# A linear-attention kernel on eight cores: where level 0 and level 6 of the pairwise decay are scaled, which engine makes query times key, and a new order of every engine's work

## The chip, the cores and the metric

The kernel runs on all eight cores of one Trainium2 chip. Each core takes one sequence of 1024 tokens and 128 channels, so no core waits for another. The metric is the device time in microseconds of the slowest core. A core has TensorE (matrix products into PSUM), VectorE, ScalarE, GpSimd and a queue for transfers, each of which works through its own list of instructions in order; semaphores tie them together.

## The reference, cut to what matters

The second layer's attention takes nearly all of the time. For each of 8 heads ("items" in the kernel) it computes, over 1024 tokens:

```python
q, k, v = (short_conv(x @ W.T, w) for W, w in ...)          # 4 taps, silu
g = -exp(A_log) * softplus(x @ Wfa.T @ Wfb.T + dt_bias)     # log decay, per token and channel
def step(S, ...):
    S = S * exp(g_t)[..., None]
    delta = b_t * (v_t - k_t @ S)
    S = S + k_t[..., None] * delta
    o = q_t @ S
out = rmsnorm(o) * o_norm_w * sigmoid(gate)  ;  out @ Wo.T
```

Around it stand a first layer and a mixture of 4 small experts (`gelu(x @ W1 + b1) @ W2`, one chosen per token), whose products of 512 columns fill TensorE at the start and at the end.

## The kernel before, in words

The tokens of an item are cut in 8 chunks of 128. Inside a chunk, the products key by key and query by key need the decay between every pair of tokens. It is built in seven **levels**: at level l, blocks of 2^l tokens are paired; the product `L` takes the keys of the first half of each pair as weights and keys and queries of the second half as the moving side (`kq` holds both, so one product serves both). After the product GpSimd scales the second halves in `kq` by the decay ahead of them and the first halves in `ks` by the decay behind (lines 1075 and 1078), and makes the decays of the next level (`dec`, line 1083; at the last level `etot`).

The steps have short names, which stand in tables of strings, one for each engine. `Pa Pk Pq Pv Pg` are the five projections of an item into PSUM (`wide`, two banks, for all but `Pg`; 4 products of 512 columns each). `Ba Ue Ul E F` make the decay `al` out of `Pa`: ScalarE takes the absolute value and the positive part, an exponential and a logarithm, and a rounding term `aw`; VectorE's `E` is three sums over 1024 columns (lines 871 to 877). `T01` to `T23` are the taps of the convolutions on VectorE, which read `wide`. `D` and `Dq` are keys and queries times decay into `kq`; `Sq` on VectorE is query times key (line 903), whose sums `M0` and `M2` make on TensorE; `M3` on VectorE turns them into the norms, `M4` shifts them, and `J` on GpSimd spreads them. `X` and `G` with the number of a level are the products that invert the chunk's matrix, `Y` the transposes between, `V` and `K` transposes of values and keys. `C0d C0s C1r C1d C1s ...` is the chain that carries the state from chunk to chunk: `r` reads the state (TensorE, then a subtraction on VectorE), `d` is the corrected value (TensorE, then a copy on ScalarE), `s` the new state (TensorE, then a sum on VectorE). `O N R W` are output, norm, gate and output projection. In the experts' part, `u` and `d` are the up and down products and `l` the logits.

The order is written out by hand. `FILL` starts item 0 beside the first half of the experts; `TURN` runs seven times, for items 0 to 6: a step with `-` belongs to the item before, one with `+` to the item after, so one turn carries item i-1, inverts item i and prepares item i+1; `LAST` handles item 7 beside the second half of the experts. `z0` waits for the experts' weights, which are loaded late into buffers that the items no longer use. On TensorE `mm` (line 395) records all products and `turn_chunks` (line 400) the transposes, so in the rows one tells products apart by their tiles.

## Time and profile before

| what | value |
|---|---|
| three runs, median (range) | 622.17 us (621.1 to 637.9) |
| the profiled execution: time, span of its slowest core | 616.54 us, 614.7 us |
| spans of the eight cores | 610.9 to 614.7 us |
| TensorE busy in the span | 520.6 us, 85% |
| VectorE, ScalarE, GpSimd busy | 67%, 60%, 49% |
| shares of the chain that ended last | TensorE 52%, VectorE 11%, ScalarE 11% |

The busy share is an average over stages. The start lasts to about 145 us, the seven turns to about 506 us, the last stage to the end. A busy TensorE is not TensorE at its peak: the records of consecutive products overlap, and each one lasts longer than it keeps the next from starting. The granted clock stands beside it: 1.00 is 2.4 GHz, 0.50 is 1.2 GHz.

### The profile page before, as it was taken

Reading aid. Unit: us, or ns where it says so; the run is one execution under the profiler, and the core shown is the slowest. Engines: PE = TensorE matmul, PEld = TensorE weight load, DVE = VectorE, ACT = ScalarE, POOL = GpSimd, SP = SyncE. Lnnn points to the kernel's source line nnn. Section 1 sums busy time; section 2 is a strip of 40 time slices with the busy share of each in tenths; the row PEclk is TensorE's granted clock in tenths of the full one; section 3 lists DMA queues with packets and bytes.
Section 4 is the critical chain, followed back from the end, with each engine's and each line's share of the span. In section 5 each row is a group of like instructions: output and inputs, shape, how many; then the busy total and the mean of one; then the engine's idle time right before and its main releaser. Section 6 shows DMA issues by size and latency. Waiting matters only on the chain.

```text
span 614.7 us, 21735 instructions; the slowest of 8 cores (610.9 to 614.7 us)
## 1 busy us (share of the span) xinstructions
PE 520.6 (85%) x9459; PEld 341.2 (56%) x9459; DVE 409.9 (67%) x667; ACT 369.9 (60%) x630; POOL 302.0 (49%) x333
## 2 busy tenths in 40 slices
PE   1676567996589899899899989989998986999995
PEld 0333224443367576576666667657666764866552
DVE  6876932576696769768778876976877783324227
ACT  3126367894664765766667577576756743337544
POOL 0000002009767658857866865885685675632001
PEclk9999698997698899989989989998988995579998
DMA  8800000000000000000000000000000004000000
GB/s 238 284 0 1 1 0 1 1 0 3 3 4 3 2 3 4 2 3 4 3 4 3 3 3 4 3 2 3 4 3 2 3 3 156 4 3 1 0 2 34
DMA packets 5374, 12.28 MB, mean 20 GB/s; under 512 B 480, under 2 KB 2592, under 8 KB 4896
## 3 DMA queue, kind: packets, MB, share of 16 engines
q1 hardware_dynamic: 5280, 10.89, 5.6%
q8 instruction: 75, 1.23, 0.8%
q14 instruction: 19, 0.16, 0.1%
HBM read 10.37 MB, written 0.52 MB: 18 GB/s over the span
## 4 chain that ended last, share of the span: by engine, by line
PE 52%; DVE 11%; ACT 11%; issue 9%; POOL 1%; DVEq 0%; ACTq 0%; SPq 0%; POOLq 0%
PE bank L395 39%; PE wide L395 11%; PE bank L400 2%; DVE aw L871 1%; DVE al L874 1%; ACT aw L766 1%; ACT at L690 1%; DVE st L998 1%; ACT L683 1%; DVE ks L888 1%; ACT at L758 1%; DVE gm L958 1%; ACT dl L796 1%; ACT osb L803 1%; ACT cq L779 1%
## 5 line engine op out<-in xcount | busy, mean ns | idle before, releaser
L1075 POOL TENSOR_TENSOR kq<-kq,dec 128x512 f32<-128x512 f32 x96 | 115.0, 1198 | 69.0 <-PE bank L395 66.7
L395 PE MATMUL wide<-xn,packs 128*128 128x512 f32 x128 | 69.2, 667 | 4.8 <-SPq L109 3.6
L395 PE MATMUL bank<-kq,ks 128*32 128x32 f32 (+2 forms) x2944 | 67.2, 213 | 6.4 <-POOL ks L1078 5.4
L395 PEld LDWEIGHTS bank<-kq,ks 128*32 128x32 f32 (+1 forms) x2944 | 55.5, 123 | 24.7 <-issue 10.8
L1078 POOL TENSOR_TENSOR ks<-ks,dec 128x256 f32<-128x256 f32 x96 | 65.0, 678 | 0.0
L1063 POOL TENSOR_TENSOR o<-o,q 128x512 f32<-128x512 f32 x16 | 22.5, 1404 | 79.4 <-ACT o L801 79.4
L796 ACT ACTIVATE dl<-bank 128x128 f32<-128x128 f32 x64 | 17.8, 278 | 72.0 <-PE bank L395 71.9
L1075 POOL TENSOR_TENSOR kq<-kq,al 128x512 f32<-128x512 f32 x16 | 26.3, 1646 | 55.5 <-PE bank L395 55.5
L395 PEld LDWEIGHTS bank<-gm,akk 32*32 32x32 f32 (+1 forms) x2432 | 40.0, 120 | 17.7 <-issue 10.5
L395 PE MATMUL bank<-gm,akk 32*32 32x16 f32 (+2 forms) x2432 | 45.5, 194 | 2.6 <-issue 2.2
L998 DVE SCALAR_TENSOR_TENSOR st<-st,etot,bank 128x128 f32<-128x128 f32 x48 | 16.6, 347 | 45.7 <-PE bank L395 45.6
L395 PEld LDWEIGHTS bank<-xb,gmc 32*32 32x32 f32 (+1 forms) x2304 | 30.4, 114 | 18.9 <-issue 9.8
L395 PEld LDWEIGHTS wide<-xn,packs 128*128 128x128 f32 x128 | 25.6, 221 | 26.2 <-issue 19.8
L991 DVE TENSOR_TENSOR rt<-vs,bank 128x128 f32<-128x128 f32 x56 | 16.1, 287 | 35.8 <-PE bank L395 35.8
L395 PE MATMUL bank<-st,kq 128*128 128x128 f32 x112 | 28.7, 342 | 11.0 <-DVE st L998 9.9
L395 PE MATMUL bank<-xb,gmc 32*32 32x16 f32 (+1 forms) x2304 | 34.8, 189 | 3.6 <-issue 1.8
L395 PE MATMUL bank<-dl,kst 128*128 128x128 f32 x112 | 29.5, 350 | 8.5 <-ACT dl L796 8.5
L1035 POOL MEMSET akk<- 128x1024 f32 x1 | 1.0, 951 | 71.1 <-POOLq L1146 71.1
L888 DVE SCALAR_TENSOR_TENSOR cq<-wide,packs,cq 128x1023 f32<-128x1023 f32 (+2 forms) x24 | 30.4, 1268 | 6.9 <-ACT cq L710 6.6
L888 DVE SCALAR_TENSOR_TENSOR cv<-wide,packs,cv 128x1023 f32<-128x1023 f32 (+2 forms) x24 | 30.7, 1277 | 3.8 <-ACT cv L710 3.7
L395 PE MATMUL bank<-rt,gmt 128*128 128x128 f32 x112 | 29.8, 353 | 3.3 <-DVE rt L991 3.2
L395 PEld LDWEIGHTS bank<-st,kq 128*128 128x128 f32 x112 | 19.3, 207 | 23.5 <-DVE st L998 17.8
(268 smaller groups left out, 1274.4 us busy)
## 6 DMA issues: line engine op xcount, KB each, us to landing
packs<-in_packs SPq DMA_DIRECT2D x1, 2104.0 KB, 17.0
z_wab<-in_wab SPq DMA_DIRECT2D x1, 1152.0 KB, 10.8
kst<-in_w SPq DMA_DIRECT2D x1, 1024.0 KB, 15.2
vs<-in_w SPq DMA_DIRECT2D x1, 1024.0 KB, 15.8
z_x_tok<-in_x SPq DMA_DIRECT2D x2, 256.0 KB, 4.8
z_x_chan<-in_x_t SPq DMA_DIRECT2D x1, 512.0 KB, 8.3
at<-in_w SPq DMA_DIRECT2D x1, 512.0 KB, 6.5
cq<-in_w SPq DMA_DIRECT2D x1, 512.0 KB, 7.4
```

What stands on the lines that cost most here:

```text
L395: return nc.tensor.matmul(out, lhsT, rhs, start=start, stop=stop, **tile)
L400: last = nc.tensor.transpose(chunk(out, g), chunk(src, 4 * half + g), ident)
L683: act.preload_act_table_set("natural_log_exp_and_others")
L690: A(at[:], wide[:], ACT.Abs, bias=z).then_inc(absz, 1)
L758: A(at[:], at[:], ACT.Exp, scale=-1.0).then_inc(texp, 1)
L796: A(dl[:, c, :], b_c[:, 0:P], ACT.Copy).then_inc(dcopy, 1)
L888: V.scalar_tensor_tensor(dst, src, w, dst, ALU.mult, ALU.add).then_inc(conv, 1)
L991: V.tensor_tensor(rt[:], chunk(vs[:, p, :], c), b_c[:, 0:P], ALU.subtract).then_inc(rsub, 1)
L998: V.scalar_tensor_tensor(st[:, c + 1, :], st[:, c, :], etot[:, c:c + 1], b_c[:, 0:P], ALU.mult, ALU.add).then_inc(snew, 1)
L1063: G.tensor_tensor(o2[:, cols(half)], o2[:, cols(half)], q2[:, p, cols(half)], ALU.add).then_inc(oq2, 1)
L1075: G.tensor_tensor(x, x, ahead[:, part].unsqueeze(1).unsqueeze(3).to_broadcast([P, 2, n // 2, h]), ALU.mult).then_inc(lup, 1)
L1078: G.tensor_tensor(x, x, each(behind[:, part], h), ALU.mult).then_inc(lup, 1)
```

## The change

1. **Level 0 without its scaling pass.** GpSimd makes the product of each pair of neighbouring decays first (step `A`, semaphore `paired`). `D` and `Dq` put the keys and queries of the first tokens times `al`, and of the second tokens times the pair's product, in `kq`: two instructions of 512 columns each instead of one of 1024. GpSimd scales the first tokens in `ks` before level 0's product, which reads keys and queries from `ks` and `cq`, so that it is now two products of 16 columns in the place of one of 32. GpSimd's passes over `kq` at level 0 are gone.
2. **Level 6 on ScalarE** (steps `Da`, `Db`): 8 pieces of `kq` (two times 64 columns) and 8 of `ks` (64 columns), each multiplied by a column of decays. GpSimd keeps only `etot`.
3. **`Sq` moves to GpSimd**, between the output's sums and the scaling of level 0.
4. **Softplus and gate from PSUM.** The rounding term is written into `wide` and the first two sums of `E` read and write there; `Pk`, which overwrites `wide`, waits for `E` (`splus`) instead of for `Ba` (`evac`). ScalarE's copy of the output to `osb` is gone: VectorE's step `O` multiplies the gate with the output straight out of PSUM, and `R` has one product instead of two.
5. **New orders** for all four engines in all three tables.

```diff
@@ orders, steady turn (TURN) and last stage (LAST), TensorE
-    "pe": """L1a -C0d -C0s L1b -C1r +Pa -C1d Va -C1s -C2r X1 -C2d L2a -C2s -C3r +Pk G1 -C3d L2b L3a -C3s -C4r
-        -C4d -C4s L3b -C5r X2 -C5d Vb -C5s +Pq -C6r L4a -C6d G2 -C6s L4b -C7r L5a -C7d X3 Pg -Oa -Ob
-        G3 +Pv L5b X4 L6a G4 L6b -Na X5 -Nb G5 +M0 +L0a +M2 +L0b -Wa -Wb X6 Ka Kb G6 +M4""".split(),
+    "pe": """-C0d L1a L1b -C0s +Pa -C1r -C1d -C1s Va -C2r -C2d X1 L2a L2b -C2s -C3r L3a Vb L3b -C3d G1 -C3s +Pk
+        -C4r -C4d X2 -C4s L4a L4b -C5r G2 -C5d -C5s +Pq -C6r X3 -C6d L5a -C6s L5b -C7r -C7d G3 Pg
+        -Oa -Ob +Pv X4 L6a L6b -Na G4 -Nb X5 +M0 +M2 -Wa G5 +M4 -Wb X6 Ka Kb G6 +L0a +L0b""".split(),
...
+    "pe": """L1a L1b -C0d -C0s -C1r Va -C1d X1 L2a -C1s L2b G1 -C2r -C2d Vb -C2s L3a -C3r X2 -C3d L3b L4a -C3s G2
+        -C4r L4b -C4d X3 z0 -C4s u16 -C5r G3 -C5d L5a L5b u17 -C5s d16 -C6r u18 X4 -C6d d17 -C6s u19
...
@@ the other engines, steady turn
+    "act": """-C0d Sv e5 H L1 -C1d +Ba +Ue -C2d +Ul Va X1 L2 L3 -C3d +Pk -C4d X2 +F h6 -C5d +Sk Vb -C6d L4 +Pq X3
+        -C7d +Z L5 Pg -Oa +Sq e7 +Pv X4 -Ob Da L6a -Na -Nb h8 X5 L6b +Q Db X6 Ka Kb G6""".split(),
+    "dve": """G0 -C0s Y0 -C1r -C1s L0 -C2r L1 -C2s -C3r +E -C3s G1 L2 Y1 -C4r +T01 -C4s +T02 -C5r +T03 -C5s G2
+        -C6r L3 Y2 -C6s L4 -C7r +T11 +T12 +T13 G3 L5 +D Y3 -Oa +T21 -Ob +T22 G4 +T23 -Ra L6a Y4 +M3
+        -Rb L6b G5 +M4 -Wa Y5 -Wb Eg +Dq Eq""".split(),
+    "pool": """L1a L1b L2a L2b L3a L3b L4a L4b L5a +A L5b -Oa -Ob L6b +Sq +L0a +L0b +J""".split(),
@@ the load of the last experts' weights
             sp.wait_ge(qqd, upto(qqd, ITEMS - 1))
+            sp.wait_ge(lprod, upto(lprod, ITEMS - 1, 2))
@@ TensorE
                         if j == 1:
-                            pe.wait_ge(evac, upto(evac, i))
+                            pe.wait_ge(splus, upto(splus, i))
...
+                        if l == 0:
+
+                            for x, src in enumerate((ks[:, p, :], cq[:])):
+                                for n, q in enumerate(EIGHTHS):
+                                    v = x * 256 + c * 32 + n % 2 * 16
+                                    last = mm(b_l[0][q, v:v + 16], ks[:, p, c * P + q.start:c * P + q.stop],
+                                              second(src, 0)[:, c * 64 + 16 * n:c * 64 + 16 * n + 16, 0],
+                                              tile_position=(0, q.start))
@@ ScalarE
+                if s[0] == "D":
+                    half = other(s)
+                    act.wait_ge(lprod, upto(lprod, i, 2 * LEVELS - 1 + half))
+                    act.wait_ge(lup, upto(lup, i, 5 * LEVELS - 8))
+                    lo = T - 2 * (T >> (LEVELS - 1))
+                    for c in range(4 * half, 4 * half + 4):
+                        ahead, behind = dec[:, lo + 2 * c:lo + 2 * c + 1], dec[:, lo + 2 * c + 1:lo + 2 * c + 2]
+                        x = kq[:, p, :, c * P + 64:(c + 1) * P]
+                        A(x, x, ACT.Copy, scale=ahead).then_inc(lsix, 1)
+                        x = ks[:, p, c * P:c * P + 64]
+                        A(x, x, ACT.Copy, scale=behind).then_inc(lsix, 1)
...
-                    A(aw[:], at[:], ACT.Identity, bias=1.0).then_inc(wround, 1)
+                    act.wait_ge(evac, upto(evac, i))
+                    A(wide[:], at[:], ACT.Identity, bias=1.0).then_inc(wround, 1)
...
-                    act.wait_ge(wo, upto(wo, i - 1))
-                    A(osb[:, cols(half)], b_o[half][:], ACT.Copy).then_inc(ocopy, 1)
@@ VectorE
-                    V.scalar_tensor_tensor(aw[:], aw[:], 1.0, at[:], ALU.subtract, ALU.subtract).then_inc(wcorr, 1)
+                    V.scalar_tensor_tensor(wide[:], wide[:], 1.0, at[:], ALU.subtract, ALU.subtract).then_inc(wcorr, 1)
...
-                    V.tensor_tensor(al[:], al[:], aw[:], ALU.subtract).then_inc(splus, 1)
+                    V.tensor_tensor(wide[:], al[:], wide[:], ALU.subtract).then_inc(splus, 1)
...
-                    V.tensor_tensor(al[:], al[:], ar[:], ALU.add).then_inc(splus, 1)
+                    V.tensor_tensor(al[:], wide[:], ar[:], ALU.add).then_inc(splus, 1)
...
-                    V.tensor_tensor(kq[:, p, 0, :], ks[:, p, :], al[:], ALU.mult).then_inc(kqd, 1)
+                    dve.wait_ge(paired, upto(paired, i))
+                    for x, decay in ((first, first(al[:], 0)[:, :, 0]), (second, dec[:, 0:HALF])):
+                        V.tensor_tensor(x(kq[:, p, 0, :], 0)[:, :, 0], x(ks[:, p, :], 0)[:, :, 0], decay,
+                                        ALU.mult).then_inc(kqd, 1)
...
+                if s[0] == "O":
+                    half = other(s)
+                    dve.wait_ge(osq, upto(osq, i, half + 1))
+                    dve.wait_ge(gact, upto(gact, i))
+                    dve.wait_ge(wo, upto(wo, i - 1))
+                    V.scalar_tensor_tensor(osb[:, cols(half)], gt[:, p, cols(half)], 1.0, b_o[half][:],
+                                           ALU.add, ALU.mult).then_inc(ogated, 1)
@@ GpSimd
+                if s == "Sq":
+                    pool.wait_ge(silu, upto(silu, i, 2))
+                    pool.wait_ge(splus, upto(splus, i))
+                    pool.wait_ge(sums, upto(sums, i - 1))
+                    G.tensor_tensor(ar[:], cq[:], ks[:, p, :], ALU.mult).then_inc(qk, 1)
...
+                if s == "A":
+
+                    pool.wait_ge(adone, upto(adone, i))
+                    pool.wait_ge(kqd, upto(kqd, i - 1))
+                    pool.wait_ge(qqd, upto(qqd, i - 1))
+                    d = al.rearrange("p (n two) -> p n two", two=2)
+                    G.tensor_tensor(dec[:, 0:HALF], d[:, :, 0], d[:, :, 1], ALU.mult).then_inc(paired, 1)
+                if s in ("L0a", "L0b"):
+                    half = level(s)[1]
+                    pool.wait_ge(sqr, upto(sqr, i, 1))
+                    pool.wait_ge(qk, upto(qk, i))
+                    pool.wait_ge(kqd, upto(kqd, i))
+                    x = first(ks[:, p, cols(half)], 0)[:, :, 0]
+                    G.tensor_tensor(x, x, second(al[:, cols(half)], 0)[:, :, 0], ALU.mult).then_inc(lup, 1)
```

**TensorE, a steady turn, from the projection `Pa` to the projection `Pk`.** Both are a row `wide<-xn,packs`; `st,kq`, `rt,gmt`, `dl,kst` are the steps `r`, `d`, `s` of the chain of chunks, `gm,akk` an `X`, `xb,gmc` a `G`, `kq,ks` a level, `square,cv` the transposes of the values. Before, from `Pa` to `Pk`:

```order
L395 MATMUL wide<-xn,packs 128x512 x2
L395 MATMUL bank<-rt,gmt 128x128
L400 MATMUL bank<-square,cv 128x128 x4
L395 MATMUL bank<-dl,kst 128x128
L395 MATMUL bank<-st,kq 128x128
L395 MATMUL bank<-gm,akk 32x16 x32
L395 MATMUL bank<-rt,gmt 128x128
L395 MATMUL bank<-kq,ks 32x2x16 x16
L395 MATMUL bank<-dl,kst 128x128
L395 MATMUL bank<-st,kq 128x128
L395 MATMUL wide<-xn,packs 128x512 x2
```

Now the last twelve rows up to `Pk`; `Pa` stands seventeen rows above `Pk`:

```order
L399 MATMUL bank<-rt,gmt 128x128
L399 MATMUL bank<-gm,akk 32x16 x32
L399 MATMUL bank<-kq,ks 32x2x16 x32
L399 MATMUL bank<-dl,kst 128x128
L399 MATMUL bank<-st,kq 128x128
L399 MATMUL bank<-kq,ks 32x2x16 x16
L404 MATMUL bank<-square,cv 128x128 x4
L399 MATMUL bank<-kq,ks 32x2x16 x16
L399 MATMUL bank<-rt,gmt 128x128
L399 MATMUL bank<-xb,gmc 32x16 x32
L399 MATMUL bank<-dl,kst 128x128
L399 MATMUL wide<-xn,packs 128x512 x2
```

`Pk` has moved behind the whole of chunk 3, and levels 2 and 3 have moved ahead of it.

**GpSimd, the end of a steady turn.** `o2<-o2,q2` are the output's two sums; `kq<-kq,al`, `ks<-ks,al` are level 0. Before:

```order
L1083 TENSOR_TENSOR dec<-dec 128x16
L1075 TENSOR_TENSOR kq<-kq,dec 128x2x4x64
L1078 TENSOR_TENSOR ks<-ks,dec 128x4x64
L1075 TENSOR_TENSOR kq<-kq,dec 128x2x4x64
L1078 TENSOR_TENSOR ks<-ks,dec 128x4x64
L1083 TENSOR_TENSOR etot<-dec 128x8
L1075 TENSOR_TENSOR kq<-kq,al 128x2x256
L1078 TENSOR_TENSOR ks<-ks,al 128x256
L1075 TENSOR_TENSOR kq<-kq,al 128x2x256
L1078 TENSOR_TENSOR ks<-ks,al 128x256
L1083 TENSOR_TENSOR dec<-al 128x512
L1052 TENSOR_TENSOR mg<-masks,gam2 128x256
```

Now:

```order
L1140 TENSOR_TENSOR dec<-dec 128x16
L1102 TENSOR_TENSOR o2<-o2,q2 128x512 x2
L1128 TENSOR_TENSOR etot<-dec 128x8
L1086 TENSOR_TENSOR ar<-cq,ks 128x1024
L1116 TENSOR_TENSOR ks<-ks,al 128x256 x2
L1091 TENSOR_TENSOR mg<-masks,gam2 128x256
```

The four passes of level 6 and the two passes over `kq` at level 0 have left; `ar<-cq,ks`, which is `Sq`, has come in behind the output's sums.

**TensorE, the last stage, the first products of the experts.** `wide<-xn,at` is an up product. Now the first two stand here; before, the first one stood behind the last chunk's `rt,gmt` of item 6, directly ahead of the gate's projection `Pg`:

```order
L399 MATMUL bank<-dl,kst 128x128
L399 MATMUL wide<-xn,at 128x512
L399 MATMUL bank<-st,kq 128x128
L399 MATMUL bank<-xb,gmc 32x16 x32
L399 MATMUL bank<-rt,gmt 128x128
L399 MATMUL bank<-kq,ks 64x2x32 x16
L399 MATMUL wide<-xn,at 128x512
L399 MATMUL bank<-dl,kst 128x128
L399 MATMUL wide<-cv,cq 128x512
```

The first up product has moved from behind chunk 7 to behind chunk 4, and two down products and four up products now stand between the chunks of item 6.

## Rows read from the trace of the kernel before

**Rows 1.** Chain of waits, start and duration of `Ba`'s first pass in four turns.

```profile
249.46 1.11 ACT at L690
300.80 1.11 ACT at L690
403.52 1.11 ACT at L690
458.00 1.11 ACT at L690
```

**Rows 2.** Stretches: length, busy us of each engine (instructions), granted clock, transfers.

```profile
300.80:352.30 51.50, 47.81 (x1147) 34.19 (x1144) 40.32 (x67) 35.28 (x63) 37.21 (x41) 0.97 0.01 3
403.50:458.00 54.50, 49.60 (x1147) 35.31 (x1145) 41.30 (x67) 35.34 (x64) 38.06 (x43) 0.94 0.01 3
458.00:514.00 56.00, 49.53 (x1147) 35.54 (x1145) 41.07 (x69) 33.07 (x61) 38.34 (x43) 0.91 0.09 28
514.00:560.00 46.00, 42.16 (x873) 31.47 (x872) 11.70 (x26) 23.33 (x46) 19.52 (x26) 0.66 0.06 24
```

**Rows 3.** Order of time, TensorE: start, us, tiles, [idle before it].

```profile
305.34 1.88 PE L395 MATMUL wide<-xn,packs 128*128 128x512 f32 x4
307.15 0.73 PE L395 MATMUL bank<-xb,gmc 32*32 32x16 f32 x64
...
310.08 0.49 PE L395 MATMUL bank<-st,kq 128*128 128x128 f32 x2 [0.67 <-DVE st L998]
...
312.22 0.46 PE L395 MATMUL bank<-kq,ks 128*32 128x32 f32 x32
312.73 0.49 PE L395 MATMUL bank<-st,kq 128*128 128x128 f32 x2
...
315.99 2.23 PE L395 MATMUL wide<-xn,packs 128*128 128x512 f32 x4
```

**Rows 4.** Order of time, the same turn, ScalarE, VectorE and GpSimd.

```profile
304.86 1.06 ACT L766 ACTIVATE aw<-at 128x1024 f32<-128x1024 f32 x1
...
305.95 1.23 DVE L871 SCALAR_TENSOR_TENSOR aw<-aw,at 128x1024 f32<-128x1024 f32 x1
...
308.54 1.22 DVE L877 TENSOR_TENSOR al<-al,ar 128x1024 f32<-128x1024 f32 x1
...
313.98 1.27 DVE L888 SCALAR_TENSOR_TENSOR ks<-wide,packs,ks 128x1021 f32<-128x1021 f32 x1
...
308.81 1.97 POOL L1075 TENSOR_TENSOR kq<-kq,dec 128x512 f32<-128x512 f32 x1 [2.73 <-PE bank L395]
...
311.84 1.11 POOL L1075 TENSOR_TENSOR kq<-kq,dec 128x512 f32<-128x512 f32 x1
```

**Rows 5.** Stretch within that turn in which the clock is low.

```profile
313.70:316.20 2.50, 2.50 (x43) 2.43 (x36) 2.50 (x5) 1.91 (x4) 1.77 (x3) 0.50 0.03 7
```

**Rows 6.** Groups of instructions: count, busy us and mean ns, idle before.

```profile
L1063 POOL TENSOR_TENSOR o<-o,q 128x512 f32<-128x512 f32 x16 | 22.5, 1404 | 79.4 <-ACT o L801 79.4
...
L748 ACT ACTIVATE vs<-bank,small 128x128 f32<-128x128 f32 x64 | 18.2, 379 | 0.7 <-PE bank L400 0.7
...
L1083 POOL TENSOR_TENSOR etot<-dec 128x8 f32<-128x8 f32 x8 | 13.6, 1695 | 0.0
...
L903 DVE TENSOR_TENSOR ar<-cq,ks 128x1024 f32<-128x1024 f32 x8 | 9.7, 1215 | 2.3 <-ACT cq L779 2.3
...
L803 ACT ACTIVATE osb<-bank 128x512 f32<-128x512 f32 x16 | 9.5, 593 | 0.0
...
L755 ACT ACTIVATE small<-small 128x8 f32<-128x8 f32 x8 | 1.7, 209 | 0.2
```

**Rows 7.** Order of time, TensorE in the last stage.

```profile
506.25 0.46 PE L395 MATMUL bank<-vs,gmt 128*128 128x128 f32 x2 [0.44 <-issue]
...
521.93 0.80 PE L395 MATMUL bank<-dl,kst 128*128 128x128 f32 x2 [1.90 <-ACT dl L796]
...
541.50 1.92 PE L395 MATMUL wide<-xn,at 128*128 128x512 f32 x2
```

109 lines of the change are left out of this document (55 added, 54 removed).

## The prediction, on record before the change was timed

> **What bounds the kernel now.** I first read the chain of waits by its times: `Ba`'s first pass comes every 51.3 us in turns 1 to 4 (51.34 from 249.46 to 300.80, 51.36 a turn from 300.80 to 403.52) and once after 54.5 [rows 1]. Seven such turns are 58% of the span of 614.7. Then the stretches: in a turn of 51.5 TensorE is busy 47.8, VectorE 40.3, GpSimd 37.2, ScalarE 35.3 [rows 2]. So no other engine is a bound by its load; TensorE's own queue is, with the waits that stand in it. Third, the order of time shows what a wait there is. One chunk of the carried chain, left to itself, takes 2.65 us from one `st,kq` to the next (310.08 to 312.73) [rows 3]: three times TensorE, one each of VectorE and ScalarE. Each of the three products keeps TensorE about 0.2 and is followed by about 0.65 in which the next of the chain can't start; what the order puts there is free, and where it puts nothing TensorE idles ([0.67] ahead of 310.08). Last, the clock: 1.2 GHz for about 3 us in each turn (0.03 of 51.5 at half speed), between `Pk` (305.34) and `Pq` (315.99), where only thin products stand [rows 3, 5]; TensorE is busy all through that stretch, so the low clock costs there. The turn of 54.5 has 0.94 instead of 0.97, one more such piece [rows 2]. In the last stage the clock stays at 1.2 GHz until the experts' wide products begin at 541.50 [rows 7]; it is 0.66 over 514 to 560 [rows 2].
>
> **The change, part by part.**
> *TensorE.* Level 0 before: 32 records of 32 columns each half, 0.4 us (312.22 [rows 3]). Now 64 of 16 columns; 64 of 16 columns take 0.7 in a `G` (307.15 [rows 3]). That is 0.3 times two halves, +0.6 a turn, nothing below since all of it is TensorE's own time.
> *ScalarE.* 16 scalings of 128 and 64 columns. With a column for scale, 128 columns out of PSUM take 0.379; 8 columns 0.209 [rows 6]; so 16 of them cost between 3.3 and 6.1. I take 3.9, nearer the low end, because records in a row overlap. Two copies to `osb` of 0.59 leave, -1.2. Net +2.7 on 35.3: 38 of 51, hidden, except that `Da` stands ahead of `L6a` and `-Na`. The Trainium skill (ScalarE: Activation LUTs, What ACT_TABLE_LOAD costs) gives 186 ns, 93 for a pointer operand and 0.833 a column, with 93 overlapped, which would be an estimate of 4.3 us for the 16; for 128 columns it gives 0.386, and the trace's 0.379 agrees.
> *VectorE.* -1.2 for `Sq` [rows 6], `D` and `Dq` as two halves each +0.3, `O` and `R` together as before. 39.4 of 51, not a bound.
> *GpSimd.* Away: level 6's four passes (1.1 each over `kq` as in [rows 4], about 0.6 over `ks` with half the columns, 3.4) and two over `kq` at level 0 (at least 1.1 each). In: `Sq`, twice the columns of `o<-o,q` at 1.404 [rows 6], so at most 2.8, at least the 1.2 that VectorE needed; I take 2.5. Load at most 34. `etot` has 8 columns and took 1.7 on average [rows 6]; I give it 0.2 now, since its neighbour on VectorE is a tap out of PSUM. The three sums of `E` leave GpSimd's way likewise: level 2's pass took 1.97 beside one and 1.11 alone [rows 4]. That is 0.9 on GpSimd, and TensorE waits there for level 2 in the new order.
> *The wait of `Pk`.* Before, `Pk` started 4.5 us behind `Ba` (300.80 to 305.34 [rows 1, 3]). Now it waits for `E`. I walk the new order from `-C0d` at 0, with the durations above. `C0s` 1.2, `Pa` 1.4 to 3.1, then `C1r C1d C1s` with nothing between them, to 4.9: 1.3 idle. On ScalarE `Ba` stands behind the copy of `C1d` and starts at 4.7. From there to the end of the rounding term it is 300.80 to 305.92, 5.1 [rows 1, 4], so 9.9; `E` begins behind chunk 3's subtraction at 10.3 and takes 305.95 to 309.76, 3.8 [rows 4]: `Pk` at 14.1. TensorE itself comes there at 13.8, after 0.7 idle ahead of each of `L3a` and `L3b`, which wait for GpSimd's 1.1 and 0.6 at level 2, and 0.7 ahead of `L3a` behind `C3r`. So the new wait costs only 0.3 itself; behind it stand `C4r` and all the rest. `Pq` needs `Pk`'s 1.8, a pass of 1.1 and three taps of 1.27 [rows 4] with the chain's sums between: 21.7, 7.6 behind `Pk` (before 10.65 [rows 3], for `Pk` stood earlier). `Pg` 28.5, `Pv` 33.8. Its evacuation, then the square of `Ob`, GpSimd's sum, `etot` and `Sq` end at 41.7; `M0` comes at 42.0, so `Sq` is just hidden. If GpSimd is 1 us later, `M2` is, and with it `M3`, `M4` and `Wb`. `M4` at 46.2, `K` at 48.8, the end of `L0b` at 52.9.
> A turn without any low clock is then 52.9, against 51.3 with one piece of it: +1.6. What is taken away from the other engines was hidden, and the lengthened stretch `Pa` to `Pk` and the unfilled chunk 1 are on the path. Six turns carry a chain (turn 0 has none): +9.6. The start and turn 0: the later `J` and longer wait of `Pk`, between 0 and 2, I take +1.
> *The last stage.* It took 108.5 from 506.25 to the end [rows 7]. The first expert product now stands behind chunk 4 instead of 7. Walked the same way: `u16` at 17 us instead of 35, `Pg` at 31, the second carry begins at 50, its 24 expert products of 0.86 (half of `Pk`, less the change of tile) and 22 of 0.2 take 25.5, output and tail 17: 92. The clock is low until the wide products come, say to 25 instead of 40; TensorE is busy some 12 us of them, which double and partly fill waits: +5. The norm's logarithm `H` now stands first in ScalarE's queue, ahead of `C0d`, with its table loads (before ahead of `C3d`, where TensorE idled 1.90 at 521.93 [rows 7]): the same or 1 more, in the 92. So 97, -11.5. The weights' load waits for one product more, under 1 us, and `z0` comes 15 us in; hidden.
> *Sum.* 9.6 + 1 - 11.5 = -1: 616 for the profiled execution (616.54). The median of the three runs lies 5.6 above that execution; -1 on 622.2 is 621, and I say **620**.
>
> **Rivals.**
> *A, the clock falls more often (slower).* In the profile it fell after 9 us of thin products between two wide ones. Now `Pa` to `Pk` leaves 11 us, emptier (1.8 us of TensorE's time in the first 3.5), and `Pk` to `Pq` leaves 6. The point that decides: a second piece of 1.2 GHz in the turn. Its price is the turn of 54.5 less 51.3, 3.2 [rows 1], less what idles there already, so 2 in six turns: 620 + 12 = 632; with GpSimd's `Sq` late too, 640. Against it: waits at `L3a` and `L3b` absorb a part. The Trainium skill (TensorE: Matmul & The Clock Gate, Why this matters for your kernels) advises against gaps between bursts of products, since the clock drops behind them; by that rule the three bare steps of chunk 1 speak against this order. Here rows 5 agree that thin work was enough for a fall.
> *B, the orders hold the clock (faster).* If no stretch falls to 1.2 GHz in the turns and the waits at `L3` are shorter than walked (GpSimd undisturbed), a turn is 50.5 instead of 52.9: six times -2.4 is -14, 606; with the last stage out of its low clock at once another -5, 600. For it: work that was behind `Pk` has moved ahead of it, so the second half of the turn is shorter. Against: the chain of `E` has lost nothing of its 12.7 us.
> *C, nothing comes in the last stage.* The experts' ScalarE passes and the table loads between gelu and exponential bind there instead, and the stage stays at 106: 629.
>
> **Numbers.** A run of this kernel can tell about 2% (12.4 us) from no change. My forecast 0.42; A 0.27; B 0.23; C 0.08, of which half lies beyond 2%. Below 609.7: B and the low end of mine, 0.27. Above 634.6: most of A, a little of C and of my high end, 0.25. Between: 0.48. The range takes B's upper half and A's lower three quarters: 601 to 638.
>
> **What would show it.** Right: `Ba`'s first pass every 52 to 54 us; TensorE's record before `Pk` released by VectorE's last sum of `E`; two gaps of 0.5 to 0.7 ahead of the products `kq,ks` of level 3; a last stage of 95 to 100 us with the clock back at 2.4 GHz within 25 us. Wrong: a turn under 51 (B); granted clock under 0.95 in the middle turns (A); `M2` waiting for GpSimd (then `Sq` is on the path); a last stage over 104 (C).

## The result and the profile after

The changed kernel takes **660.4 us** (median of 4 runs, 655.5 to 663.5); the kernel before, run beside it on the same chip, 626.0. The ratio of the undisturbed runs is 1.052, 95% interval 1.032 to 1.072: slower. (Ratios compare undisturbed runs alone, medians take in all, so the two can differ by a little.) The forecast was 620, range 601 to 638. The profiled execution took 658.3 us with a span of 656.4 on core 3; in the kernel before it was 616.5 with 614.7 on core 4.

Where the 41.7 us between the two spans are, from the starts of `Ba`'s first pass (L708 after, L690 before) and of the last stage's first `vs,gmt` product:

| part | before, core 4 | after, core 3 | difference | mean of the eight cores, before and after | forecast |
|---|---|---|---|---|---|
| start to the first `Ba` | 98.8 | 100.6 | +1.8 | 99.5, 100.5: +1.0 | +1, with turn 0 |
| seven turns, first to last `Ba` | 359.2 | 403.0 | +43.8 | 358.4, 395.5: +37.1 | +9.6 |
| last `Ba` to the last stage | 48.2 | 54.2 | +6.0 | 48.3, 53.0: +4.7 | in the turns |
| last stage | 108.5 | 98.6 | -9.9 | 106.2, 100.2: -6.0 | -11.5 |

The two cores flatter the last stage: core 4 has the longest of the kernel before (103.9 to 108.5), core 3 the shortest of the changed one (98.6 to 102.6). Over all cores it gains 6 us, half of what was forecast, and the turns lose over 40. In them TensorE has more to do, and ScalarE has, too (35.3 us a turn before, 38.3 after); VectorE and GpSimd have less. The sections of the page on busy time, on the span in 40 slices and on the costliest groups, after (to be read beside [rows 2, 6]):

```profile
span 656.4 us, 22956 instructions; the slowest of 8 cores (644.8 to 656.4 us)
PE 549.9 (84%) x9971; PEld 357.4 (54%) x9971; DVE 393.5 (60%) x675; ACT 398.7 (61%) x745; POOL 248.8 (38%) x293
PE   1684769977788899899988979998897899899995
PEclk9998799996876699679869997997898699579999
L399 PE MATMUL wide<-xn,packs 128*128 128x512 f32 x128 | 83.0, 785 | 2.8 <-DVE ks L916 2.7
L399 PE MATMUL bank<-kq,ks 128*32 128x32 f32 (+2 forms) x2432 | 60.0, 224 | 15.8 <-issue 13.2
```

GpSimd and VectorE are relieved as planned (38% and 60%), ScalarE is at 61%: all hidden. The wide products take 785 ns on average instead of the 667 ns of the page before, with the same columns: more of them ran at the lower clock. And the small products of the levels now have 13.2 us of idle time that is put down to "issue": TensorE waited for nothing that the profile shows.

Both are seen in the order of time. A turn of core 3 at three stretches, then of core 0 two whole turns (columns: stretch, its length, busy time and instructions of TensorE, weight load, VectorE, ScalarE, GpSimd, then the granted clock, DMA share, GB/s):

```profile
core 3: us, PE busy (x) PEld busy (x) DVE busy (x) ACT busy (x) POOL busy (x), PEclk, DMA share, GB/s
329.60:333.60 4.00, 2.96 (x105) 2.28 (x106) 1.86 (x4) 4.00 (x6) 0.00 (x0) 1.00 0.02 4
333.60:344.60 11.00, 10.34 (x197) 6.66 (x189) 6.17 (x10) 3.80 (x11) 7.48 (x10) 0.54 0.02 4
344.60:386.00 41.40, 38.04 (x924) 26.94 (x924) 30.35 (x54) 30.53 (x62) 21.40 (x24) 1.00 0.01 3
...
core 0: us, PE busy (x) PEld busy (x) DVE busy (x) ACT busy (x) POOL busy (x), PEclk, DMA share, GB/s
267.94:321.78 53.84, 47.49 (x1208) 33.52 (x1208) 38.40 (x67) 38.30 (x77) 29.87 (x35) 1.00 0.01 3
321.78:378.68 56.90, 51.62 (x1208) 36.05 (x1208) 38.41 (x67) 38.31 (x77) 28.92 (x34) 0.91 0.01 3
```

For about 11 us of the turn TensorE runs at 1.2 GHz (0.54 is nearly all of it at half), where the kernel before had one piece of some 3 us a turn [rows 5]. And core 0 shows the same instructions in 53.84 us when the clock holds and in 56.90 when it doesn't. The cores run one program, but their clocks fall at different times, so the cores of one run are a comparison of their own. Over all cores and turns 2 to 6 (40 turns), length against the inverse of the granted clock gives a line: 57.3 us at the mean of 0.916, 34.5 us for a unit of the inverse, 54.2 us at full clock. The clock's part of the mean turn is 3.1 us by this line; the one turn with the full clock, 53.84, makes it 3.5.

The turn with the full clock can be laid beside the walk of the prediction (TensorE on core 0, whole turn; start, us, engine, line, group, idle time before and its releaser in brackets; `Ba` starts at 267.94, 4.7 in the walk):

```profile
273.45 0.55 PE L399 MATMUL bank<-kq,ks 128*32 128x32 f32 x32 [0.37 <-POOL ks L1137]
275.19 0.46 PE L399 MATMUL bank<-kq,ks 128*32 128x32 f32 x32 [0.38 <-POOL ks L1137]
277.19 1.98 PE L399 MATMUL wide<-xn,packs 128*128 128x512 f32 x4
283.99 0.72 PE L399 MATMUL bank<-xb,gmc 32*32 32x16 f32 x64 [1.49 <-issue]
285.82 1.88 PE L399 MATMUL wide<-xn,packs 128*128 128x512 f32 x4
297.90 1.88 PE L399 MATMUL wide<-xn,packs 128*128 128x512 f32 x4
306.08 0.64 PE L399 MATMUL wide<-at,square 128*32 128x256 f32 x8
315.88 0.46 PE L399 MATMUL bank<-vs,gmt 128*128 128x128 f32 x2
317.89 0.46 PE L399 MATMUL bank<-kq,ks 128*32 128x32 f32 x30 [1.08 <-issue]
```

`Pk` starts 9.25 us behind `Ba` (walk 9.4), `Pq` 17.9 (17.0, and a stall of 1.49 stands ahead of it), `Pv` 30.0 (29.1), `M0` 38.1 (37.3), the next turn 47.9 (48.2). The walk holds to there within 0.9 us. VectorE's last sum of `E` stands in the same turn as

```profile
275.91 1.23 DVE L905 TENSOR_TENSOR al<-wide,ar 128x1024 f32<-128x1024 f32 x1
```

It ends at 277.14 and `Pk` starts at 277.19, without idle time before it: the new wait is just covered. At the end of the turn comes a second stall, 1.08, between level 1's small products, and the turn closes at 53.84. What the walk had no term for is the word issue, and what it set to nothing is the clock.

The transfers of the trace say what issue is. One of the longest stalls of core 3 within the turns is this (first TensorE's row, then all that the transfer queues moved from 388.5 to 392.2):

```profile
391.98 0.25 PE L399 MATMUL bank<-kq,ks 128*32 128x32 f32 x2 [2.18 <-issue]
...
q8 instruction: 1, 0.02, 2.3%
```

The one packet, 16 KB of instructions, runs from 389.06 to 390.42, and TensorE goes on 1.56 us after its end. It is nearly always so. On the eight cores, between the second `Ba` and the last, TensorE has 98 stalls named issue of over 0.4 us; 88 of them end 1.3 to 1.65 us after the end of a packet of that queue, where a moment taken at random has such a packet in 6 cases of 100. So most of these stalls are waits for the next instructions. The queue brings some nine packets a turn for TensorE's 2416 products and weight loads; an estimate, if all are for TensorE, is 260 of them in a packet. 64 small products with their weight loads pass in 0.7 us, so a packet's worth of them would pass in 1.4 us, where the packet ahead of a stall takes about 1.3 us itself and 1.3 to 1.65 more until TensorE goes on.

### The profile page after: what moved, and what is told of

Its sections match the earlier page's. It is cut to its first block, busy times and chain, and to the rows that moved or that the text cites. A ratio compares the mean times of both kernels' runs of the same rounds, so it can differ in the third digit from the quotient of the medians.

```text
span 656.4 us, 22956 instructions; the slowest of 8 cores (644.8 to 656.4 us)
## 1 busy us (share of the span) xinstructions
PE 549.9 (84%) x9971; PEld 357.4 (54%) x9971; DVE 393.5 (60%) x675; ACT 398.7 (61%) x745; POOL 248.8 (38%) x293
## 4 chain that ended last, share of the span: by engine, by line
PE 57%; ACT 14%; issue 7%; DVE 6%; POOL 1%; ACTq 0%; DVEq 0%; POOLq 0%
PE bank L399 40%; PE wide L399 15%; PE bank L404 2%; ACT L703 2%; ACT kq L755 1%; ACT o L839 1%; DVE rt L1021 1%; ACT ks L757 1%; ACT o L841 1%; DVE ks L916 1%; ACT L669 1%; ACT xb L762 1%; ACT cv L729 1%; DVE aqc L973 1%; ACT kq L669 1%
## 5 line engine op out<-in xcount | busy, mean ns | idle before, releaser
L1134 POOL TENSOR_TENSOR kq<-kq,dec 128x512 f32<-128x512 f32 x80 | 91.0, 1138 | 148.4 <-PE bank L399 147.9
L399 PE MATMUL wide<-xn,packs 128*128 128x512 f32 x128 | 83.0, 785 | 2.8 <-DVE ks L916 2.7
L399 PE MATMUL bank<-kq,ks 128*32 128x32 f32 (+2 forms) x2432 | 60.0, 224 | 15.8 <-issue 13.2
L399 PEld LDWEIGHTS bank<-kq,ks 128*32 128x32 f32 (+1 forms) x2432 | 49.9, 132 | 24.5 <-issue 16.1
L1102 POOL TENSOR_TENSOR o<-o,q 128x512 f32<-128x512 f32 x16 | 21.2, 1324 | 90.3 <-ACT o L831 90.3
L1137 POOL TENSOR_TENSOR ks<-ks,dec 128x256 f32<-128x256 f32 x80 | 52.9, 661 | 0.0
L399 PEld LDWEIGHTS wide<-xn,packs 128*128 128x128 f32 x128 | 29.7, 253 | 29.3 <-issue 24.9
L399 PE MATMUL bank<-xb,gmc 32*32 32x16 f32 (+1 forms) x2304 | 37.1, 194 | 7.4 <-issue 6.4
L916 DVE SCALAR_TENSOR_TENSOR ks<-wide,packs,ks 128x1023 f32<-128x1023 f32 (+2 forms) x24 | 30.7, 1279 | 11.9 <-ACT ks L729 11.7
L399 PEld LDWEIGHTS bank<-st,kq 128*128 128x128 f32 x112 | 23.0, 229 | 25.8 <-issue 13.7
L399 PEld LDWEIGHTS bank<-rt,gmt 128*128 128x128 f32 x112 | 19.5, 213 | 19.9 <-DVE rt L1021 17.8
```

The source lines that it names most:

```text
L399: return nc.tensor.matmul(out, lhsT, rhs, start=start, stop=stop, **tile)
L916: V.scalar_tensor_tensor(dst, src, w, dst, ALU.mult, ALU.add).then_inc(conv, 1)
L1102: G.tensor_tensor(o2[:, cols(half)], o2[:, cols(half)], q2[:, p, cols(half)], ALU.add).then_inc(oq2, 1)
L1134: G.tensor_tensor(x, x, ahead[:, part].unsqueeze(1).unsqueeze(3).to_broadcast([P, 2, n // 2, h]), ALU.mult).then_inc(lup, 1)
L1137: G.tensor_tensor(x, x, each(behind[:, part], h), ALU.mult).then_inc(lup, 1)
```

## The experiments

Theories: **T1**, the clock: between `Pa` and `Pk` TensorE has thin work and falls to 1.2 GHz for long. **T2**, the stalls named issue, where small products stand side by side. **T3**, the new steps themselves. **T4**, `Pk`'s wait for `E`. **T5**, formed later: the order of the turns. "Mean turn" below is over all cores and turns 2 to 6 of the profiled run; the kernel before has 52.1 at clock 0.96, the changed one 57.3 at 0.916. Times are medians of all runs. A ratio compares with the kernel before run beside it, whose medians were 618 to 632.

**Fillers in the bare gaps.**

```diff
-    "pe": """-C0d L1a L1b -C0s +Pa -C1r -C1d -C1s Va -C2r -C2d X1 ...
+    "pe": """-C0d L1a L1b -C0s +Pa -C1r i0 -C1d i0 -C1s Va -C2r i0 -C2d X1 ...
...
+                if s[0] == "i":
+                    pe.wait_ge(xcopy, upto(xcopy, i, int(s[1])))
+                    mm(b_inv[:, 256:512], ones_mean, xn[:, 0:256])
```

> The changed kernel with seven extra products of 128x256 on TensorE in each turn, one in each bare gap of the state chain (chunks 1, 2, 3, 4, 5 and 7), into an unused half of the bank of the inverse; nothing reads them. They cost about 7 x 0.1 us a turn where they fall outside a gap. Theory T1 (the thin stretch from Pa to Pk lets the clock fall for about 10 us a turn, and this is most of the 7 us a turn by which the forecast missed): the 1.2 GHz stretch after Pa shrinks to 3 us or goes, the mean granted clock of the middle turns rises from 0.89 to 0.95 or more, a turn falls from 58.4 to 52 to 55 us, the kernel to 625 to 640. Theory T2 (instruction supply to TensorE stands still where many small products stand together, 2.2 us a turn): the clock may rise, but the stalls stay, and a turn keeps 56 us or more; kernel 645 to 660. Theory T3 (the new steps themselves cost the turn): nothing changes, or +0.7 us a turn, 660 to 665.

Measured: 666.6, at least 659.1, mean turn 57.0 at 0.927, by the time no better than the changed kernel. The last turn before the last stage now holds the full clock on 7 of 8 cores and takes 52.0 to 52.5 us, but the other turns keep their 56 to 60. One filler (chunk 7) has to wait for a copy, `xb`, 9.2 us in all. TensorE's waits show that the stalls stay:

```profile
PE bank L399 <- issue: 21.4, 16, 2.2
PE bank L399 <- ACT xb L766: 9.2, 6, 2.5
```

So filling gaps alone is no cure. T1 in its simple form is weakened.

**The sums back in SBUF**, the new order kept.

```diff
-                    A(wide[:], at[:], ACT.Identity, bias=1.0).then_inc(wround, 1)
+                    A(aw[:], at[:], ACT.Identity, bias=1.0).then_inc(wround, 1)
...
-                            pe.wait_ge(splus, upto(splus, i))
+                            pe.wait_ge(evac, upto(evac, i))
```

> The changed kernel with one part undone: the rounding term and the sums of softplus are kept in SBUF again, so that Pk waits only for the copies that empty its two banks, and not for E; the order is that of the change. T4 (the wait of Pk for E is on the path): Pk starts up to 2 us earlier, a turn is 1 to 2 us shorter, kernel 648 to 655. T1, T2 and T3: TensorE comes to Pk later than E ends (13.8 us against 10.3 after the turn's start), so nothing changes: 655 to 664.

> A second look at the same kernel as the run before it, as a base for its profile: within 1% of it under every theory.

Measured: 667.8 and, run again, 671.1; mean turn 59.2 and 58.9. No theory had it slower than the changed kernel. GpSimd's groups (core 3 of each; first the changed kernel, then this one) show that its passes take longer on average:

```profile
L1134 POOL TENSOR_TENSOR kq<-kq,dec 128x512 f32<-128x512 f32 x80 | 91.0, 1138 | 148.4 <-PE bank L399 147.9
L1137 POOL TENSOR_TENSOR ks<-ks,dec 128x256 f32<-128x256 f32 x80 | 52.9, 661 | 0.0
```

```profile
L1134 POOL TENSOR_TENSOR kq<-kq,dec 128x512 f32<-128x512 f32 x80 | 98.4, 1230 | 126.1 <-PE bank L399 125.4
L1137 POOL TENSOR_TENSOR ks<-ks,dec 128x256 f32<-128x256 f32 x80 | 61.1, 764 | 0.0
...
PE bank L399 <- POOL ks L1137: 13.1, 9, 2.7
```

The averages hide what happens. In one turn of this kernel (core 3) VectorE's sums of `E`, now in SBUF, run from 274.01 to 278.47, and GpSimd's passes beside and behind them are

```profile
273.29 1.15 POOL L1134 TENSOR_TENSOR kq<-kq,dec 128x512 f32<-128x512 f32 x1
274.40 1.65 POOL L1137 TENSOR_TENSOR ks<-ks,dec 128x256 f32<-128x256 f32 x1
...
277.47 1.96 POOL L1134 TENSOR_TENSOR kq<-kq,dec 128x512 f32<-128x512 f32 x1
279.39 0.64 POOL L1137 TENSOR_TENSOR ks<-ks,dec 128x256 f32<-128x256 f32 x1
279.99 1.10 POOL L1134 TENSOR_TENSOR kq<-kq,dec 128x512 f32<-128x512 f32 x1
```

Most of the ten passes of a turn are as in the changed kernel; the ones that overlap a sum take up to 1 us more, 1.65 instead of 0.67 and 1.96 instead of 1.10. That is about 1.9 us of GpSimd's time in a turn (92 and 103 ns on the average of ten passes each). TensorE waits for GpSimd 13.1 us on this core instead of 2.5, and 8.7 instead of 3.7 on the mean of the cores. So in the new order this step of the change earned 1.6 to 1.9 us a turn. On T4 the run says little, for it takes away the wait of `Pk` and adds this one; that the wait costs nothing in the new order is read from the changed kernel itself, where `Pk` starts 0.05 us after `E` ends.

**`Pk` moved up** to the end of chunk 2, with the sums in SBUF (`-C2s +Pk -C3r L3a Vb L3b ...`).

> The new order with the sums in SBUF, as e2b_sbuf_sums (668 us), and Pk moved up on TensorE to the end of chunk 2, ahead of L3a, Vb, L3b and G1, as early as its banks allow. T1 (the thin stretch from Pa to Pk is what lets the clock fall for 10 us a turn): clock of the middle turns from 0.87 to 0.92 or more, a turn 2 to 3 us shorter, kernel 645 to 655. T2: nothing changes in the small groups, 660 to 670.

Measured: 677.8, mean turn 60.1 at 0.864. Against T1: a shorter way from `Pa` to `Pk` raised no clock, and `Pk` in front of the chain delayed it (TensorE waits 13.5 us for `rt` and 11.3 for `st`, in the changed kernel 10.0 and 2.6). Issue stays at 21.2 us.

**The new steps in the old orders**, first as they are, then with the sums in SBUF.

> All new steps of the change (level 0 in pairs, level 6 on ScalarE, gate and sums from PSUM, query times key on GpSimd) in the three orders of the kernel before, with only the places of the new steps filled in. T1 and T2 (the orders lose the time: wide products apart from each other, thin groups next to each other): turns of 51.5 to 54 us, last stage of the kernel before (about 108 us), kernel 622 to 640. T3 (the steps lose the time, in any order): turns of 56 us or more, kernel 655 or more, above the changed kernel since the gain of 10 us in the last stage goes too.

> The new steps in the old orders, as e3_old_orders (687 us), but with rounding term and softplus sums in SBUF, and so Pk waiting for the copies of its banks alone, as in the kernel before. T4: the 33 us that TensorE waited for the sums ahead of Pk go: a turn of 55.5 to 57 us instead of 60.1, kernel 655 to 665, below or level with the changed kernel. What is left above the kernel before is then the price of the other new steps (level 0 in pairs above all). If another wait takes its place (the convolution's passes or the copies): 670 to 685.

Measured: 687.3 (mean turn 60.1) and 648.4 (636.4 to 651.4; mean turn 54.4 at 0.946). Between them lies one wait:

```profile
PE wide L398 <- DVE al L904: 33.0, 8, 4.4
```

With `Pk` early in the queue its wait for `E` is 4.1 us, eight times, and without it the mean turn is 5.7 us shorter; the kernel of 648.4 is below what any theory had said (655 and more). With the sums in SBUF the old order carries the new steps in 54.4 us, the new order in 59.2 (e2b). That speaks for T5, and leaves some 2.3 us over the kernel before for T3.

**The kernel before, `Pk` waiting for `E`** (one line, `evac` to `splus`).

> The kernel before with one edit: Pk on TensorE waits for the softplus sums E instead of the copies that empty its two banks; all else, the order of Pk among it, stays. T4 (the wait matters wherever Pk stands early in the turn, as it does in the old order, and is covered in the new one): Pk starts at E's end, 10 us after the turn's start against 4.3 now, and 3 to 4 us a turn are lost, 25 to 35 us in all: 645 to 660. If the wait costs nothing (other work stands behind Pk that TensorE has to do anyway and the chain makes up for it), the time stays at 620 to 632; then the old orders with the new steps lost their 27 us over the changed kernel elsewhere.

Measured: 675.3 where the kernel before had 617.9 to 635.8, mean turn 58.4 at 0.904. The wait alone costs the old order 6.3 us a turn and 45 us by the medians (57 over the fastest). 35.9 us are shown as waiting, 4.3 a turn; the rest goes with the lower clock. T4 is right for the old order; the new order was needed to make the sums in PSUM bearable.

**The new orders alone**, with the steps of the kernel before.

> The orders alone: the steps and waits of the kernel before (level 0 unpaired, level 6 on GpSimd, sums in SBUF, query times key on VectorE, Pk waiting for its banks alone) in the new orders of filling, turns and last stage. T5 (the order of the turns is what loses the time: same steps with sums in SBUF took 54.4 us a turn in the old order and 59.2 in the new one): turns of 55.5 to 58 us at a clock of 0.92 or less, last stage 10 us shorter, kernel 640 to 655. T3 (the new steps lose it, level 0 doubled first): turns of 51.5 to 53, kernel 608 to 620.

Measured: 701.2, ratio 1.124 (1.106 to 1.143), mean turn 63.1. The direction is T5's, the size isn't: GpSimd without its relief is late in the new order.

```profile
PE bank L396 <- POOL ks L1079: 42.8, 26, 4.6
PE bank L396 <- issue: 10.9, 10, 2.0
PE bank L396 <- DVE rt L992: 9.5, 25, 0.4
```

So steps and orders belong together; neither half of the change is better than the whole in the turns, but for the order with the steps that wait for less (e8).

**Level 0's products**, halved in the changed kernel (`for x, src in enumerate((ks[:, p, :],)):`), doubled in the kernel before (`for _ in range(2 if l == 0 else 1):`).

> The changed kernel without level 0's query products, so 64 instead of 128 small products a turn at level 0 (that part of the output is left out). T2 (instruction supply: TensorE stands still where some 128 small products or more stand together, about 2.3 us a turn in all): both the 64 products (0.6 to 0.9 us) and the stall in them (0.5 to 1.2 us) go, a turn is 1.2 to 2 us shorter, and the ten stages together 8 to 16 us: 644 to 652. T1 (the clock alone): only the products go, and TensorE thins out a little more: 655 to 660, with the sum of the waits named issue unchanged at 21 to 23 us.

> The kernel before with each of level 0's 64 small products issued twice, into the same place, so 128 of them in each turn, in the old order. T3/T2: the products themselves cost 0.6 us a turn, and instruction supply 0.5 to 1.2 us more: +9 to +16 us over the kernel before, 633 to 645, and the waits named issue rise from 5.8 us to 10 or more. T1: the added small products only fill TensorE, +0.6 us a turn at most, 622 to 632, clock as before at 0.97.

Measured: 640.6 for the first, which leaves out a part of the output, 20 us under the changed kernel; mean turn 55.5, and 51.7 where the clock is full, 2.1 under the 53.84 of the changed kernel at full clock. Issue falls from 23.2 to 11.1 us (slowest core of each), though only level 0 was touched. The second: 642.6 against 630.2, +12.4, mean turn 53.8; issue rises from 5.8 to 7.7 only, not to the 10 that T2 had said. So 64 small products more go with about 2 us on the mean turn in either order, where the prediction had 0.6, but not by the same way. In the new order most of it is stalls. In the old one nothing of it is left at full clock: two turns of the second kernel ran so, in 50.8 and 50.9 us and without a stall, and the one such turn of the steps and turns of the kernel before (e10b) took 50.8. There the 1.7 us a turn are a second piece of low clock in most turns (0.94 instead of 0.97) and 0.4 us more of issue.

**Small groups spread.** First chunks 0 to 5 of TensorE's order, then level 0 also, from the turn's end to ahead of `X6` and of `G6`.

```diff
-    -C0d L1a L1b -C0s +Pa -C1r -C1d -C1s Va -C2r -C2d X1 L2a L2b -C2s -C3r L3a Vb L3b -C3d G1 -C3s +Pk
-    -C4r -C4d X2 -C4s L4a L4b -C5r G2 -C5d ...
+    -C0d L1a -C0s L1b +Pa -C1r -C1d Va -C1s -C2r X1 -C2d L2a -C2s L2b -C3r L3a Vb -C3d L3b -C3s G1 +Pk
+    -C4r X2 -C4d L4a -C4s G2 -C5r L4b -C5d ...
```

The second kernel has, besides:

```diff
-        -Oa -Ob +Pv X4 L6a L6b -Na G4 -Nb X5 +M0 +M2 -Wa G5 +M4 -Wb X6 Ka Kb G6 +L0a +L0b""".split(),
+        -Oa -Ob +Pv X4 L6a L6b -Na G4 -Nb X5 +M0 +M2 -Wa G5 +M4 -Wb +L0a X6 Ka Kb +L0b G6""".split(),
```

> The changed kernel with TensorE's order in chunks 0 to 5 changed in one respect: the groups of small products are spread again (L1a and L1b, X1, L2a and L2b, L4a and G2 and L4b each apart, with products of the state chain between), while the wide ones stay where they are, Pk after chunk 3. T2 (small products side by side outrun the instruction supply, 14 of the 23 us of waits named issue stand in chunks 1 to 5): issue falls to 8 to 12 us, a turn by 1 to 2 us, kernel 645 to 653. T1 (the distance from Pa to Pk is what matters, for the clock): within 4 us of the changed kernel.

> As e9_spread_small (651 us), and level 0's 128 small products are moved on TensorE from the turn's end, where 64 of level 1 follow them, to two places between wide ones (ahead of X6, and between Kb and G6); GpSimd has scaled their inputs 7 us before. T2 (small products side by side cost supply, and the stalls at the turn's boundary are what the clock falls after): issue falls from 14 to under 8 us, the clock of the middle turns rises to 0.94 or more, a turn from 56.3 to 54 to 55 us, kernel 636 to 644. If the stalls follow the number of small products and not their place: issue stays at 14 us, 648 to 655.

Measured: 650.9 (mean turn 56.3) and 641.1, ratio 1.017 (1.006 to 1.027), mean turn 55.7. TensorE's waits, of the first and of the second (core 3 of each; after had 23.2, 17 times):

```profile
PE bank L399 <- issue: 14.4, 14, 1.9
```

```profile
PE bank L399 <- issue: 5.5, 7, 2.0
```

and two turns of the second:

```profile
325.10:380.40 55.30, 50.07 (x1210) 35.10 (x1208) 38.56 (x67) 38.27 (x77) 29.85 (x36) 0.94 0.01 3
380.40:433.20 52.80, 47.68 (x1211) 33.72 (x1209) 38.31 (x67) 38.37 (x78) 29.94 (x36) 1.00 0.01 3
```

This is the test that decides for T2: no step, wait or size was changed, only which groups stand next to each other. Three quarters of the stalls are gone (21.7 us on the mean of the cores in the changed kernel, 4.9 now), and the ratio to the kernel before falls from 1.052 to 1.017, 19 of 34 us by the medians. The two whole turns differ by the clock alone. At full clock, ten turns take 52.4 to 52.8 us, 1.4 under the changed kernel's 53.84. The expectation missed on the clock, though: 0.94 or more was forecast for the mean of the turns, and it is 0.917, since in this run TensorE was granted 0.81 or less through nearly all of turn 2, on every core (60.2 us on average). The four turns behind it take 54.6, in the changed kernel 57.0.

**Spread and filled**: three fillers in chunks 1 and 5 on top.

> As e13_spread_all with three extra products of 128x256 a turn in bare gaps of chunks 1 and 5, as in e1_fillers; nothing reads them. T1 with T2 (thinness behind the turn's boundary lets the clock fall once the stalls are gone, too): clock 0.97 or more, turn 52 to 54 us, kernel 628 to 638. T2 alone: as e13_spread_all, within 3 us.

Measured: 645.8 (635.9 to 677.2), ratio 1.016 (1.003 to 1.030), level with the one before. In its profiled run the mean turn is 54.0 at 0.973, the best clock of all kernels with the new turns, as T1 with T2 had said; the time of 628 to 638 is met by the best run alone. But single turns still lose one or two pieces (57.7 at 0.91), so what starts a fall in them stays open. Side by side, over all cores and turns 2 to 6 of the profiled runs:

| kernel | mean turn, us | of it at 0.50 | at 0.81 | issue | turns at full clock |
|---|---|---|---|---|---|
| before | 52.1 | 4.4 | 0 | 0.5 | none |
| changed | 57.3 | 9.6 | 0 | 2.7 | one, 53.84 |
| filled (e1) | 57.0 | 6.6 | 3.8 | 2.1 | eight, 52.0 to 53.0 |
| spread (e13) | 55.7 | 5.3 | 11.5 | 0.4 | ten, 52.4 to 52.8 |
| spread and filled (e15) | 54.0 | 3.0 | 0 | 0.4 | 23, 52.4 to 53.4 |

With the stalls gone and the clock full, the new order with the new steps takes 52.4 us. The steps and turns of the kernel before took 50.8 in their one turn at full clock (core 0 of e10b), so 1.6 us a turn belong to neither clock nor stalls.

**The last stage.** Its new order with the kernel before, twice; and with the new steps on old turns (e8's).

> The kernel before with the new order of the last stage alone (without the new steps): the ten microseconds that the last stage gained in the changed kernel (98.6 us against 108.5) come by themselves: 612 to 622, turns as before at 51.3 to 52. If the gain needed the new steps of the last stage (level 6 on ScalarE, the gate from PSUM), it stays at 626 to 632.

> The same kernel as e10_new_last_alone: the kernel before with the new order of the last stage alone. By the other runs with this order of the last stage (98 to 105 us, with the old steps too) it takes 100 to 104 us against 104 to 108.5 before, and the kernel is 3 to 8 us faster than the kernel before: ratio 0.985 to 0.995. If the gain is lost elsewhere: ratio 1.00 or more.

> As e8_old_orders_sbuf (648 us: the new steps but for the sums in PSUM, fillings and turns in the old orders), with the last stage in the new order. The last stage takes 99 to 102 us instead of 109, and the kernel 636 to 642, 8 to 12 us above the kernel before; if the turns' state at the hand-over matters, 643 to 650.

Measured: 634.2 (ratio 1.020, 0.988 to 1.053) and 629.1 (1.015, 1.000 to 1.030): the order alone brings nothing that can be told, though the stage is 103 to 107 us long in the second, against 104 to 108.5. With the new steps (e14) it takes 101 to 105, and the kernel 637.0, ratio 1.014 (1.006 to 1.022). So my expectation of e10b was wrong: what the stage gains it gains from order and steps together.

**Level 0 unpaired** in e14: level 0's products, `D`, `Dq` and GpSimd's level 0 are those of the kernel before, `A` is gone, the small products are 64 a turn again, and the rest of the moves stays.

```diff
-                        if l == 0:
-
-                            for x, src in enumerate((ks[:, p, :], cq[:])):
...
-                    for x, decay in ((first, first(al[:], 0)[:, :, 0]), (second, dec[:, 0:HALF])):
-                        V.tensor_tensor(x(kq[:, p, 0, :], 0)[:, :, 0], x(ks[:, p, :], 0)[:, :, 0], decay,
-                                        ALU.mult).then_inc(kqd, 1)
+                    V.tensor_tensor(kq[:, p, 0, :], ks[:, p, :], al[:], ALU.mult).then_inc(kqd, 1)
```

> As e14_old_turns_new_last (637 us), with level 0 unpaired as in the kernel before (64 small products a turn instead of 128, GpSimd scaling both operands): level 6 on ScalarE, gate from PSUM, query times key on GpSimd, the sums in SBUF, fillings and turns in the old orders, the last stage in the new one. If the pairing is what the turns lost (e7: +12 us by doubled level 0 alone): turns of 51.5 to 52.5 us, last stage 100 to 103, kernel 618 to 626, ratio to the kernel before 0.98 to 0.995. If the other moves cost the turn too: ratio 1.00 or more.

Measured: 626.8 against 617.6: ratio 1.017 (1.014 to 1.019), mean turn 53.8 at 0.949, last stage 104 to 106. Not faster. The moves cost a turn even without the pairing, and the trace shows two waits that the kernel before doesn't have. The transposes of the keys, which need the whole of level 6, wait 0.93 us in every turn (core 2):

```profile
297.90 0.33 ACT L741 ACTIVATE ks<-ks,dec 128x64 f32<-128x64 f32 x1
...
298.33 1.06 PE L402 MATMUL bank<-square,ks 128*128 128x128 f32 x8 [0.93 <-POOL kq L1099]
```

The profile names GpSimd, whose pass had ended at 297.67; ScalarE's last piece of level 6 ends at 298.23, and TensorE starts 0.10 later, the same in all 18 such waits of cores 0, 2 and 4. And level 6's product waits about 0.67 in most turns for a pass of VectorE (L951) that now stands behind the gate's `O`. Together they make 1.5 us of the mean turn's 1.7. No run takes either move back alone, and in the new order neither wait appears. None of these kernels beats the kernel before.

## Why the prediction was wrong

- **The turn, the step that failed.** "A turn without any low clock is then 52.9 [...]: +1.6." Measured 57.3 on average, +5.2 over the 52.1 of before counted alike, and +7 on the slowest core. Of the 4.4 us above 52.9 the clock has 3.1 to 3.5, the rest stands where the walk has no term; the one turn that can be read at full clock is 0.9 above it, with 2.6 us of issue stalls inside, a part of which other waits would have filled. Where both are gone (e13, e15) the turn is 52.4. So the walk was right to half a microsecond, but for a turn without stalls and at full clock, which the changed kernel never ran. Against the 50.8 of the kernel before at full clock, the 5.2 us are 1.6 that the walk had, 1.4 of stalls (53.84 less 52.4) and 2.2 more of low clock (3.5 for 1.3); each rests on few turns at full clock.
- **That the turn would have no low clock** rested on nothing but the walk; it was the base of the sum, where the kernel before had a piece in every turn. Rival A named the fall and its place, and its sign came true (clock under 0.95 in the middle turns, its own mark). Its price didn't: one more piece for 2 us, 632 to 640, where TensorE is at 1.2 GHz for 9.6 us of the mean turn, 5.2 more than before, and the clock costs over 3 us a turn. The prediction also read that the clock fell after 9 us of thin products; it was low from 313.70 at the latest [rows 5], 6.5 us behind the end of `Pk` [rows 3].
- **Rivals B and C.** No turn is under 51 us, so B is out, and it would have been with the clock held, too: the turns at full clock take 52.4 at the least where B had 50.5. The last stage is not over 104, so C is out, though the stage went only half the way that was forecast.
- **Level 0 on TensorE, +0.6 a turn.** The products themselves were counted right (0.7 us a half, 314.48 to 315.88 for both in the turn above); what follows from them wasn't. 128 side by side, with 64 of level 1 behind them, run ahead of the instruction packets: without 64 of them the turn is 2.1 us shorter at full clock (e4).
- **`Pk`'s wait for `E`, 0.3.** Right: `Pk` starts 0.05 us after `E` ends, and TensorE comes there just then, so no wait is recorded; in the old order it would have been 4 us (e3, e5). `Pk` came 9.25 us behind `Ba`, 9.4 in the walk. The gaps ahead of `L3a` and `L3b` are there, 0.37 and 0.38 for the 0.7 forecast.
- **ScalarE, VectorE, GpSimd: hidden.** 38.3, 38.4 and 29.9 us of the turn, forecast 38, 39.4 and up to 34. `Sq` took 2.37 (2.5) and no product waited for it; `etot` 0.21 (0.2). ScalarE's 16 pieces take 4.4 us (301.64 to 303.86 and 309.41 to 311.63 in the turn above), where the prediction took 3.9. In this order they are hidden; in the old one they are not, for e16 has ScalarE's level 6 and VectorE's `O` ahead of TensorE's next product: a load far under the bound doesn't show that a step is off the path.
- **Sums in PSUM make GpSimd faster.** Right in kind, at the level that was named, and twice as much: the prediction had 0.9 us for the pass over `kq`, and e2b shows one over `ks` lengthened by as much besides.
- **The last stage, -11.5.** The sign is right, the size isn't: -9.9 between the two slowest cores, which is luck of the pair, and -6.0 on the mean of the cores. And e10b shows that the order alone, to which I had put it, gives 0.7 us on that mean (105.5 for 106.2). This term is off by 5.5 us, the turns by over 30.
- **The rule of the Trainium skill** (TensorE: Matmul & The Clock Gate, Why this matters for your kernels) against idle gaps between bursts of products. The prediction held it against the bare chunk 1. The page speaks of gaps far longer than the 0.4 us ones that stand there, so it had no bearing on them. The clock did fall within 8 us behind `Ba` in 28 of 40 turns, yet e1, which filled just those gaps, won 0.3 us a turn.

What stays open: why the next packet of instructions comes late behind groups of small products and not earlier, and why one turn keeps its clock and the next, with the same instructions, doesn't. That the low clock shrinks when stalls and gaps are taken away is seen in the profiled runs (9.6 us a turn, then 5.3 in e13 and 3.0 in e15); what starts a fall isn't.

## What to carry to other kernels

Before groups of tiny matrix products are put together so that the wide ones can spread, look for idle time named issue behind such groups in the profile, and look whether a packet of the instruction queue ends shortly before each stall does. Here 128 of them side by side instead of 64 cost three times what the products take (2.1 us for 0.7), while the old order took 64 more at no cost in the turns with the full clock. A sum made against a turn that already has a piece of low clock must not assume a turn without one: price the low clock from two turns of the same instructions on different cores, before anything is run. Compare stages over all cores, not between the slowest core of each kernel: here that made 9.9 us out of 6. And when steps and the order of the work are changed together, run the order with the old steps and the steps with the old order: here each was slower than both together (687 and 701 us for 660), so neither half could be judged by the whole.
